# A graph-network kernel on one Trainium2 core: in the first edge phase TensorE adds the gathered rows into PSUM, and VectorE reads two constant tiles from PSUM

## The chip, the cores and the metric

The program runs on one core of one Trainium2 chip. A core has five engines that run their own instruction streams and meet at semaphores: TensorE (PE; PEld is its weight load), VectorE (DVE), ScalarE (ACT), GpSimd (POOL) and SyncE (SP, which here only issues DMAs). Matmul results land in PSUM, eight banks of 512 float32 for each of 128 partitions. The metric is the device time of one execution in microseconds. The kernel before takes 2360.56 us, the median of three runs (2356.93 to 2361.73).

## The reference

There are 6250 nodes with 96 features and 106250 edges, sorted by destination, each with 32 features. Two graph layers follow each other, each on a layer-normalized and rectified copy of x.

```python
# layer 0 (the first edge phase computes what stands up to segment_sum)
edge_input = concatenate([h[src], edge_attr])          # 96 + 32
messages = gelu(edge_input @ mW1 + mb1) @ mW2 + mb2
gates = sigmoid(gelu(edge_input @ gW1 + gb1) @ gW2 + gb2)
aggregated = segment_sum(messages * gates, dst)
update = gelu(concatenate([h, aggregated]) @ uW1 + ub1) @ uW2 + ub2
x = x + layernorm(h + update) * ln_g + ln_b
# layer 1 (the second edge phase computes the sum and the maximum)
h_mean = segment_sum(h[src], dst) / max(degree, 1)
h_max = segment_max(relu(h @ W_pool + b_pool)[src], dst)
x = x + leaky_relu(batch_norm(h @ W_self1 + h_mean @ W_neigh1)
                   + batch_norm(h @ W_self2 + h_max @ W_neigh2))
```

## The kernel before

Edges are padded to 832 tiles of 128 edges. Four tiles are a group (GROUP = 4), so each edge phase is a loop over 208 groups (NG). The loops of all engines have the same steps, and an engine works in a step on groups that lie some steps back; `step.item(k)` is the group k steps ago.

**Node work first (`prepare`).** For every node the part of the first layer's two hidden products that depends on the node alone is computed once (96 message columns and 96 gate columns, ROW0 = 192) and stored in DRAM as `table0`.

**First edge phase (`gather0`, `edges0`).** For each group:
- SP loads the group's 512 source numbers (`indices`, line 371) and its edge features (`stream`, line 374).
- POOL issues four indirect DMAs (line 495), one for each tile: they fetch the rows of `table0` for 128 sources into `rows`, a ring of four groups (RING). POOL may start a group when the group four before it has been added up.
- TensorE multiplies the edge features by the edge weights into two PSUM banks (line 752; `stream` is the loaded weight, `w_edge` moves through, 384 columns, twice).
- VectorE adds gathered rows and product, `pre = rows + ps` (line 990, 768 columns). It waits for the gathers of the group here.
- ScalarE applies gelu to the gate half and the message half of `pre` (lines 607 and 609). VectorE multiplies the gate half by `w_gate` and sums it up into one logit for each edge (line 981, four times). ScalarE takes the tanh (line 600), VectorE makes the gate of it (line 999).
- VectorE builds four matrices `onehot` (line 1009): it compares `columns`, a row 0..127 that is the same in each partition, with each edge's destination `dst_rel`, and multiplies by the edge's gate. TensorE multiplies messages and `onehot` (line 762), which sums the gated messages by destination in a window of 128 nodes, and VectorE adds the window to `sum_feat` (line 1018), interleaved one to one with the `onehot` of another group.

On TensorE a step of `edges0` is the product of group s (line 752) and then the sum of group s-2 (line 762). On VectorE it is the logits of s-1, the addition of s, the gate of s-1, and then four pairs of `onehot` of s-1 and window of s-3.

**Node update (`update`)** between the phases computes layer 0's result and writes `table1`.

**Second edge phase (`gather1`, `edges1`).** It has the same frame: POOL issues four gathers from `table1` for each group (line 543); TensorE turns the pooled part (line 838), VectorE runs a segmented maximum over it (line 1106), TensorE turns it back (line 846), ScalarE keeps the last edge of each destination (line 668), and TensorE picks these and sums the rows with matrices `onehot` (lines 830 and 854; line 1085 builds them from `columns` and `dst_rel`, without a gate). VectorE adds windows of sums and maxima (lines 1093 and 1099).

Nothing plans the order at run time. It is the order of the code on each engine's stream, and the semaphore waits in it.

## Time and profile before

| | |
|---|---|
| median of three runs | 2360.56 us |
| span of the profiled execution | 2364.9 us |
| first edge phase (first gather to last) | about 57 to 1113 us |
| node update | about 1113 to 1224 us |
| second edge phase | about 1224 to 2272 us |
| busy over the span: PE, DVE, ACT, POOL | 65%, 72%, 25%, 72% |

The profiled execution's span is the only time given for it, and it lies 0.2% above the median of the runs; what follows is worked out within that span. The span is almost wholly the two edge phases. A busy share is the time in which an engine worked; where POOL issues a gather, the work of the gather on POOL is counted, the transfer itself is not. The granted clock is TensorE's, as a share of its 2.4 GHz; it has two levels, 2.4 and 1.2 GHz, so 0.82 means that a part of the stretch ran at the lower one.

### The profile page before, as it was taken

Reading aid. Unit: us, or ns where it says so; the run is one execution under the profiler, and the core shown is the slowest. Engines: PE = TensorE matmul, PEld = TensorE weight load, DVE = VectorE, ACT = ScalarE, POOL = GpSimd, SP = SyncE. Lnnn points to the kernel's source line nnn. Section 1 sums busy time; section 2 is a strip of 40 time slices with the busy share of each in tenths; the row PEclk is TensorE's granted clock in tenths of the full one; section 3 lists DMA queues with packets and bytes.
Section 4 is the critical chain, followed back from the end, with each engine's and each line's share of the span. In section 5 each row is a group of like instructions: output and inputs, shape, how many; then the busy total and the mean of one; then the engine's idle time right before and its main releaser. Section 6 shows DMA issues by size and latency. Waiting matters only on the chain. (4 is left out here: it accounts for less than half of the span.)

```text
span 2364.9 us, 43959 instructions
## 1 busy us (share of the span) xinstructions
PE 1545.5 (65%) x8119; PEld 1147.3 (49%) x8119; DVE 1708.9 (72%) x6985; ACT 592.3 (25%) x1718; POOL 1701.0 (72%) x1794
## 2 busy tenths in 40 slices
PE   5566666666666666665776676666666666666675
PEld 4333433343343443343446666655566655566542
DVE  8777777777777777777657776777777777777767
ACT  5222222222222222222462212212221222212213
POOL 6777777777777777776457777777777777777733
PEclk8778888888888888887778888898888899988986
DMA  5333333333333333333034444444444444444421
GB/s 177 91 91 90 92 91 91 92 89 92 91 90 92 92 89 92 91 90 78 28 100 120 118 119 117 119 118 119 118 117 119 118 119 117 117 120 118 116 73 60
DMA packets 214454, 240.60 MB, mean 102 GB/s; under 512 B 97210, under 2 KB 165562, under 8 KB 214426
## 3 DMA queue, kind: packets, MB, share of 16 engines
q0 software_dynamic: 79872, 164.11, 28.0%
q1 hardware_dynamic: 134182, 76.07, 11.8%
q8 instruction: 8, 0.13, 0.0%
q14 instruction: 20, 0.16, 0.0%
q10 hardware_dynamic: 372, 0.12, 0.0%
HBM read 226.85 MB, written 13.26 MB: 102 GB/s over the span
## 5 line engine op out<-in xcount | busy, mean ns | idle before, releaser
L495 POOL DMA_INDIRECT rows<-table,indices x832 | 801.6, 964 | 258.6 <-issue 255.8
L543 POOL DMA_INDIRECT rows<-table,indices x832 | 793.2, 953 | 267.4 <-issue 243.3
L762 PE MATMUL ps<-onehot,msg 128*97 128x128 f32 x1664 | 290.4, 329 | 392.4 <-DVE sum_feat L1018 389.4
L762 PEld LDWEIGHTS ps<-onehot,msg 128*97 128x97 f32 x1664 | 234.4, 197 | 551.4 <-DVE sum_feat L1018 529.8
L668 ACT ACTIVATE ends<-ps,is_end 128x96 f32<-128x96 f32 x832 | 215.6, 342 | 829.8 <-PE ps L846 826.4
L752 PE MATMUL ps<-w_edge,stream 128*128 128x384 f32 x832 | 412.7, 633 | 0.0
L1106 DVE TENSOR_TENSOR_SCAN scanned<-stream,ps 96x512 f32<-96x512 f32 x208 | 252.8, 1215 | 198.3 <-PE ps L838 195.7
L990 DVE TENSOR_TENSOR pre<-rows,ps 128x768 f32<-128x768 f32 x208 | 198.5, 954 | 234.1 <-DMA rows<-table,indices 231.5
L838 PE MATMUL ps<-ident,rows 128*96 128x128 f32 x832 | 147.6, 305 | 278.5 <-DMA rows<-table,indices 277.7
L1085 DVE TENSOR_SCALAR onehot<-columns,dst_rel 128x128 f32<-128x128 f32 x832 | 248.8, 299 | 97.5 <-PE ps L854 91.9
L1009 DVE TENSOR_SCALAR onehot<-columns,dst_rel,gate 128x128 f32<-128x128 f32 x832 | 285.9, 344 | 31.7 <-DVE gate L999 16.3
L830 PE MATMUL ps<-onehot,ends 128*96 128x128 f32 x1664 | 256.5, 303 | 50.4 <-ACT ends L668 48.2
L854 PE MATMUL ps<-onehot,rows 128*97 128x128 f32 x1664 | 267.1, 313 | 14.0 <-DVE onehot L1085 12.0
L830 PEld LDWEIGHTS ps<-onehot,ends 128*96 128x96 f32 x1664 | 219.7, 184 | 80.6 <-ACT ends L668 40.9
L838 PEld LDWEIGHTS ps<-ident,rows 128*96 128x96 f32 x832 | 91.5, 136 | 320.0 <-DMA rows<-table,indices 246.6
L854 PEld LDWEIGHTS ps<-onehot,rows 128*97 128x97 f32 x1664 | 233.2, 196 | 19.2 <-DVE sum_feat L1093 16.0
L752 PEld LDWEIGHTS ps<-w_edge,stream 128*128 128x128 f32 x832 | 193.3, 257 | 91.4 <-issue 64.0
L1018 DVE TENSOR_TENSOR sum_feat<-sum_feat,ps 97x128 f32 x832 | 232.3, 279 | 1.9 <-PE ps L762 0.9
L1099 DVE TENSOR_TENSOR max_feat<-max_feat,ps 96x128 f32 x832 | 230.3, 277 | 2.1 <-PE ps L830 0.9
L1093 DVE TENSOR_TENSOR sum_feat<-sum_feat,ps 97x128 f32 x832 | 231.2, 278 | 0.8 <-PE ps L854 0.6
L607 ACT ACTIVATE gate_act<-pre 128x384 f32<-128x384 f32 x208 | 108.7, 523 | 367.2 <-DVE pre L990 367.2
L981 DVE CUSTOM_DVE_ANT_0 gate_act<-gate_act,w_gate 128x96 f32<-128x96 f32 x832 | 169.4, 258 | 18.7 <-issue 16.6
(112 smaller groups left out, 1211.1 us busy)
## 6 DMA issues: line engine op xcount, KB each, us to landing
stream<-same_dst SPq DMA_DIRECT2D x208, 192.0 KB
rows<-table,indices POOLq DMA_INDIRECT x1664
stream<-in_edge_attr_t SPq DMA_DIRECT2D x208, 64.0 KB, 2.1
indices<-in_src_lanes SPq DMA_DIRECT2D x416, 2.0 KB, 1.7
table<-rows SPq DMA_DIRECT2D x13, 386.0 KB, 3.4
table<-pre SPq DMA_DIRECT2D x13, 384.0 KB, 2.5
stream<-inv_degree SPq DMA_DIRECT2D x13, 192.0 KB, 2.8
out<-x_nodes SPq DMA_DIRECT2D x13, 192.0 KB, 1.9
```

The lines of the kernel that those rows point to most:

```text
L495: nc.gpsimd.indirect_dma_start(rows[:, slot, j * ROW0:(j + 1) * ROW0], None, table0[:, :], bass.IndirectOffsetOnAxis(ap=indices[:, slot, j ...
L543: nc.gpsimd.indirect_dma_start(rows[:, slot, j * ROW1:(j + 1) * ROW1], None, table1[:, :], bass.IndirectOffsetOnAxis(ap=indices[:, slot, j ...
L752: last = nc.tensor.matmul(ps[:, 2 * (slot % 2) + j, 0:2 * ROW0], stream[:, slot, 0:P], w_edge[:, 2 * j:2 * j + 2, :].rearrange("p t f -> p ...
L762: last = nc.tensor.matmul(ps[0:D + 1, 4 + slot % 2, j * P:(j + 1) * P], msg[:, slot % 2, j, :], onehot[:, slot % 2, j, :], start=True, sto ...
L830: last = nc.tensor.matmul(ps[0:D, 6 + slot % 2, j * P:(j + 1) * P], ends[:, slot % 2, j, :], onehot[:, slot, j, :], start=True, stop=True)
L838: last = nc.tensor.transpose(ps[0:D, slot % 2, j * P:(j + 1) * P], rows[:, slot, j * ROW1 + D + 1:(j + 1) * ROW1], ident[:, :])
L854: last = nc.tensor.matmul(ps[0:D + 1, 4 + slot % 2, j * P:(j + 1) * P], rows[:, slot, j * ROW1:j * ROW1 + D + 1], onehot[:, slot, j, :], s ...
L1009: last = nc.vector.tensor_scalar(onehot[:, slot % 2, j, :], columns[:, :], dst_rel[:, bass.ds(at * GROUP + j, 1)], gate[:, slot % 2, j:j + ...
L1018: nc.vector.tensor_tensor(window, window, ps[0:D + 1, 4 + slot % 2, j * P:(j + 1) * P], ALU.add)\
L1085: last = nc.vector.tensor_scalar(onehot[:, slot, j, :], columns[:, :], dst_rel[:, bass.ds(at * GROUP + j, 1)], None, ALU.is_equal)
L1093: nc.vector.tensor_tensor(window, window, ps[0:D + 1, 4 + slot % 2, j * P:(j + 1) * P], ALU.add)\
L1106: nc.vector.tensor_tensor_scan(scanned[:, slot % 2, :], stream[0:D, slot, :], ps[0:D, slot % 2, :], 0.0, ALU.mult, ALU.max).then_inc(scan_ ...
```

## The change

In the first edge phase the addition of gathered rows and product leaves VectorE. TensorE starts the product in PSUM without closing it (`stop=False`), and when the gathers of the group have landed it multiplies the gathered rows by the identity into the same banks (two more matmuls of 384 columns). ScalarE's two gelus read PSUM instead of `pre`. The waits go with it: TensorE waits for `gathered` where VectorE did; POOL's ring is released by `rows_added`, which TensorE now raises; TensorE's next product into the same banks waits for the message gelu instead of the addition.

Two constant tiles are copied to PSUM: `columns` and `w_gate` into bank 7 ahead of the first phase, `columns` into bank 3 ahead of the second. VectorE's `onehot` (both phases) and its logits read them there. Bank 3 is taken from the transposes back of the second phase, which had banks 2 and 3 in turn and now use bank 2 alone; so their wait for ScalarE is one group tighter. `pre`, `gate_act` and `msg` share one SBUF tensor.

```diff
@@ first edge phase, ScalarE
-                    z = pre[:, slot % 2, :].rearrange("p (t k f) -> p t k f", t=GROUP, k=2)
-                    wait(act, pre_added, at + 1)
+                    z = ps[:, 2 * (slot % 2):2 * (slot % 2) + 2, 0:2 * ROW0].rearrange("p b (t k f) -> p b t k f", t=2, k=2)
+                    wait(act, rows_added, at + 1)
@@ first edge phase, TensorE, product of group s
-                    wait(pe, pre_added, at - 1)
+                    wait(pe, msg_gelu, at - 1)
...
-                            w_edge[:, 2 * j:2 * j + 2, :].rearrange("p t f -> p (t f)"), start=True, stop=True)
-                    last.then_inc(pre_product, 1)
+                            w_edge[:, 2 * j:2 * j + 2, :].rearrange("p t f -> p (t f)"), start=True, stop=False)
+                    last.then_inc(edge_product, 1)
@@ first edge phase, TensorE, behind the sum of group s-2
+                if (c := step.item(0)):
+                    at, slot, turn = c
+                    wait(pe, gathered[slot], (turn + 1) * 64)
+                    for j in range(GROUP // 2):
+                        last = nc.tensor.matmul(
+                            ps[:, 2 * (slot % 2) + j, 0:2 * ROW0], ident[:, :],
+                            rows[:, slot, 2 * j * ROW0:2 * (j + 1) * ROW0], start=False, stop=True)
+                    last.then_inc(rows_added, 1)
@@ GpSimd, gather0
-                wait(pool, pre_added, at - RING + 1)
+                wait(pool, rows_added, at - RING + 1)
@@ VectorE, ahead of the first edge phase
+            dve.wait_ge(prep_stored[0], 16 * ((NCH + 1) // 2))
+            dve.wait_ge(prep_stored[1], 16 * (NCH // 2))
+            nc.vector.memset(msg[:, :, :, D:D + 1], 1.0).then_inc(sums_zero, 1)
+            columns_ps, w_gate_ps = ps[:, 7, 0:P], ps[:, 7, P:P + D]
+            dve.wait_ge(u1_ready, 2)
+            nc.vector.tensor_copy(columns_ps, columns[:, :]).then_inc(constants_placed, 1)
+            nc.vector.tensor_copy(w_gate_ps, w_gate[:, :]).then_inc(constants_placed, 1)
@@ first edge phase, VectorE
-                            out=gate_act[:, slot % 2, j, :], in0=gate_act[:, slot % 2, j, :], in1=w_gate[:, :],
+                            out=gate_act[:, slot % 2, j, :], in0=gate_act[:, slot % 2, j, :], in1=w_gate_ps,
...
-                if (c := step.item(0)):
-                    at, slot, turn = c
-                    wait(dve, gathered[slot], (turn + 1) * 64)
-                    wait(dve, pre_product, at + 1)
-                    wait(dve, msg_gelu, at - 1)
-                    nc.vector.tensor_tensor(pre[:, slot % 2, :].rearrange("p (b f) -> p b f", b=2),
-                                            rows0(slot).rearrange("p (b f) -> p b f", b=2),
-                                            ps[:, 2 * (slot % 2):2 * (slot % 2) + 2, 0:2 * ROW0], ALU.add)\
-                      .then_inc(pre_added, 1)
...
-                        last = nc.vector.tensor_scalar(onehot[:, slot % 2, j, :], columns[:, :],
+                        last = nc.vector.tensor_scalar(onehot[:, slot % 2, j, :], columns_ps,
@@ second edge phase, TensorE and VectorE
-                    wait(pe, ends_done, at - 1)
+                    wait(pe, ends_done, at)
...
-                        last = nc.tensor.transpose(ps[:, 2 + slot % 2, j * D:(j + 1) * D],
+                        last = nc.tensor.transpose(ps[:, 2, j * D:(j + 1) * D],
...
+            columns_ps = ps[:, 3, 0:P]
+            nc.vector.tensor_copy(columns_ps, columns[:, :]).then_inc(constants_placed, 1)
...
-                        last = nc.vector.tensor_scalar(onehot[:, slot, j, :], columns[:, :],
+                        last = nc.vector.tensor_scalar(onehot[:, slot, j, :], columns_ps,
```

VectorE's stream in the loop of the first edge phase, before: the end of the logits, the addition, the gate, and the first pairs of `onehot` and window (`TENSOR_LOAD` reads the window's place into registers).

```order
L981 ISA logit 128x1
L990 TENSOR_TENSOR pre<-rows,ps 128x768
L999 TENSOR_SCALAR gate<-tanh 128x4
L970 TENSOR_LOAD dst_i
L1009 TENSOR_SCALAR onehot<-columns,dst_rel,gate 128x128
L1018 ISA
L1018 TENSOR_TENSOR sum_feat<-sum_feat,ps 97x128
```

The same place after (`edge_work` is the shared tensor; `ps` in the logits and in `onehot` is bank 7).

```order
L998 ISA edge_work,logit<-edge_work,ps 128x96
L998 ISA logit 128x1
L1007 TENSOR_SCALAR gate<-tanh 128x4
L987 TENSOR_LOAD dst_i
L1017 TENSOR_SCALAR onehot<-ps,dst_rel,gate 128x128
L1026 ISA
L1026 TENSOR_TENSOR sum_feat<-sum_feat,ps 97x128
```

The addition is gone, so nothing stands between the last logit and the gate that waits for the tanh of that logit; the order of the rest is kept.

TensorE's stream in the same loop, before: product and sum in turn.

```order
L762 MATMUL ps<-onehot,msg 97x128 x4
L752 MATMUL ps<-w_edge,stream 128x384 x2
L86 REGISTER_ALU
L86 ISA
L762 MATMUL ps<-onehot,msg 97x128 x4
L86 REGISTER_ALU
L752 MATMUL ps<-w_edge,stream 128x384 x2
```

After: product of s, sum of s-2, then the rows of s, which wait for the gathers.

```order
L771 MATMUL ps<-rows,ident 128x384 x2
L754 MATMUL ps<-w_edge,stream 128x384 x2
L86 REGISTER_ALU
L86 ISA
L764 MATMUL ps<-onehot,edge_work 97x128 x4
L771 MATMUL ps<-rows,ident 128x384 x2
L86 REGISTER_ALU
L754 MATMUL ps<-w_edge,stream 128x384 x2
```

Two matmuls of 384 columns have come in for each group, and the next group's product and the sum stand in the stream behind the wait for the gathers.

## Rows read from the trace of the kernel before

**Rows 1.** The page's busy time of each engine over the span

```profile
PE 1545.5 (65%) x8119; PEld 1147.3 (49%) x8119; DVE 1708.9 (72%) x6985; ACT 592.3 (25%) x1718; POOL 1701.0 (72%) x1794
```

**Rows 2.** Busy time by stretch, first and second edge phase (stretch, length, engines, granted clock)

```profile
57.00:1113.00 1056.00, 661.48 (x2481) 411.37 (x2481) 771.82 (x3715) 256.60 (x622) 801.64 (x832) 0.82 0.36 91
1224.00:2272.00 1048.00, 708.39 (x4978) 624.86 (x4976) 754.61 (x2686) 220.08 (x835) 793.16 (x832) 0.89 0.47 118
```

**Rows 3.** POOL's waits, first edge phase (total us, times, longest us)

```profile
POOL rows L495 <- issue: 255.8, 823, 5.3
...
POOL rows L495 <- DVE pre L990: 0.3, 1, 0.3
```

**Rows 4.** POOL's gathers, first edge phase (busy us, mean ns | idle before)

```profile
L495 POOL DMA_INDIRECT rows<-table,indices x832 | 801.6, 964 | 258.6 <-issue 255.8 <-DMA indices<-in_src_lanes 2.4 <-DVE pre L990 0.3
```

**Rows 5.** POOL's gathers, second edge phase

```profile
L543 POOL DMA_INDIRECT rows<-table,indices x832 | 793.2, 953 | 267.4 <-issue 243.3 <-DMA indices<-in_src_lanes 18.4 <-PE ps L854 5.8
```

**Rows 6.** POOL's gathers from 59 to 73 us

```profile
L495 POOL DMA_INDIRECT rows<-table,indices x12 | 11.4, 949 | 3.7 <-issue 3.7
```

**Rows 7.** Timeline of POOL and VectorE, two gathers (start us, length us)

```profile
506.42 0.94 POOL L495 DMA_INDIRECT rows<-table,indices  x1 [0.30 <-issue]
...
506.62 0.35 DVE L1009 TENSOR_SCALAR onehot<-columns,dst_rel,gate 128x128 f32<-128x128 f32 x1 [0.16 <-DVE gate L999]
...
507.54 0.34 DVE L1009 TENSOR_SCALAR onehot<-columns,dst_rel,gate 128x128 f32<-128x128 f32 x1
507.67 1.02 POOL L495 DMA_INDIRECT rows<-table,indices  x1 [0.30 <-issue]
```

**Rows 8.** Timeline of VectorE, a delayed onehot

```profile
85.51 0.51 DVE L1009 TENSOR_SCALAR onehot<-columns,dst_rel,gate 128x128 f32<-128x128 f32 x1
85.76 0.28 DVE L1018 TENSOR_TENSOR sum_feat<-sum_feat,ps 97x128 f32 x1
```

**Rows 9.** VectorE's groups, first edge phase

```profile
L1009 DVE TENSOR_SCALAR onehot<-columns,dst_rel,gate 128x128 f32<-128x128 f32 x824 | 283.2, 344 | 31.3 <-DVE gate L999 15.9 <-issue 0.2
L1018 DVE TENSOR_TENSOR sum_feat<-sum_feat,ps 97x128 f32 x816 | 227.7, 279 | 0.0
L990 DVE TENSOR_TENSOR pre<-rows,ps 128x768 f32<-128x768 f32 x207 | 197.5, 954 | 231.7 <-DMA rows<-table,indices 229.1 <-PE ps L752 2.5
...
L999 DVE TENSOR_SCALAR gate<-tanh 128x4 f32<-128x4 f32 x206 | 35.3, 171 | 0.0
...
L955 DVE TENSOR_TENSOR dst_rel<-dst_rel,ps 128x416 f32<-128x416 f32 x2 | 1.1, 584 | 1.5 <-PE ps L730 1.5
```

**Rows 10.** A VectorE group of the node work

```profile
L951 DVE TENSOR_SCALAR is_end<-is_end,lane 128x832 f32<-128x832 f32 x1 | 0.7, 653 | 0.0
```

**Rows 11.** VectorE's groups, second edge phase

```profile
L1106 DVE TENSOR_TENSOR_SCAN scanned<-stream,ps 96x512 f32<-96x512 f32 x207 | 251.5, 1215 | 195.8 <-PE ps L838 193.2 <-issue 1.7
L1085 DVE TENSOR_SCALAR onehot<-columns,dst_rel 128x128 f32<-128x128 f32 x832 | 248.8, 299 | 97.5 <-PE ps L854 91.9 <-issue 4.6
```

**Rows 12.** Timeline of TensorE's sums and products at both clocks

```profile
599.93 1.11 PE L762 MATMUL ps<-onehot,msg 128*97 128x128 f32 x8 [1.18 <-DVE sum_feat L1018]
...
600.89 1.46 PE L752 MATMUL ps<-w_edge,stream 128*128 128x384 f32 x4
...
606.14 2.67 PE L752 MATMUL ps<-w_edge,stream 128*128 128x384 f32 x4
...
609.99 2.02 PE L762 MATMUL ps<-onehot,msg 128*97 128x128 f32 x8 [1.19 <-DVE sum_feat L1018]
```

**Rows 13.** Timeline of the first group's gelu, logits and tanh

```profile
71.03 0.52 ACT L607 ACTIVATE gate_act<-pre 128x384 f32<-128x384 f32 x1
...
71.59 0.26 DVE L981 CUSTOM_DVE_ANT_0 gate_act<-gate_act,w_gate 128x96 f32<-128x96 f32 x1 [1.95 <-ACT gate_act L607]
...
72.43 0.30 ACT L600 ACTIVATE tanh<-logit,b_gate 128x4 f32<-128x4 f32 x1 [0.46 <-DVE logit L981]
```

**Rows 14.** Timeline of the last group's addition

```profile
1115.02 0.96 DVE L990 TENSOR_TENSOR pre<-rows,ps 128x768 f32<-128x768 f32 x1 [2.36 <-DMA rows<-table,indices]
```

More of the change, by code:

```diff
@@ L125, in gnn @@
         stream = sb("stream", [P, RING, CHUNK])
-        pre = sb("pre", [P, 2, GROUP * ROW0])
-        gate_act = sb("gate_act", [P, 2, GROUP, D])
-        msg = sb("msg", [P, 2, GROUP, D + 1])
+        edge_work = sb("edge_work", [P, 2 * GROUP * (2 * D + 1)])
+        table_rows = edge_work[:, 0:2 * GROUP * ROW0].rearrange("p (s f) -> p s f", s=2)
+        gate_act = edge_work[:, 0:2 * GROUP * D].rearrange("p (s t f) -> p s t f", s=2, t=GROUP)
+        msg = edge_work[:, 2 * GROUP * D:].rearrange("p (s t f) -> p s t f", s=2, t=GROUP)
         logit = sb("logit", [P, 2, GROUP])
@@ L235, in gnn @@
         gathered = sems("gathered", RING)
-        pre_product = sem("pre_product")
-        pre_added = sem("pre_added")
+        edge_product = sem("edge_product")
+        rows_added = sem("rows_added")
+        constants_placed = sem("constants_placed")
         gate_gelu = sem("gate_gelu")
@@ L322, in as_column @@
             return v.rearrange("(n a) -> n a", a=1)
-        def rows0(slot):
-            return rows[:, slot, 0:GROUP * ROW0]
         def tile_rows(t):
@@ L360, in store0 @@
                     sp.dma_start(tile_rows(table0)[:, bass.ds(at * 4, 4), :],
-                                 pre[:, slot, :].rearrange("p (t f) -> p t f", f=ROW0)).then_inc(prep_stored[slot], 16)
+                                 table_rows[:, slot, :].rearrange("p (t f) -> p t f", f=ROW0))\
+                      .then_inc(prep_stored[slot], 16)
             walk_nodes(sp, 3, store0)
@@ L372, in load0 @@
                   .then_inc(index_loaded[slot], 16)
-                wait(sp, pre_product, at - RING + 1)
+                wait(sp, edge_product, at - RING + 1)
                 sp.dma_start(stream[:, slot, 0:P], edge_attr_t[:, bass.ds(at * P, P)])\
@@ L400, in _ @@
             sp.wait_ge(same_stored, 16)
-            sp.wait_ge(pre_product, NG)
+            sp.wait_ge(edge_product, NG)
             for slot in range(RING):
@@ L586, in prepare @@
                     wait(act, prep_stored[slot], turn * 16)
-                    nc.scalar.activation(pre[:, slot, :].rearrange("p (b f) -> p b f", b=2),
+                    nc.scalar.activation(table_rows[:, slot, :].rearrange("p (b f) -> p b f", b=2),
                                          ps[:, 2 + 2 * slot:4 + 2 * slot, 0:2 * ROW0], ACT.Copy).then_inc(prep_evac, 1)
@@ L603, in edges0 @@
                     at, slot, turn = c
-                    z = pre[:, slot % 2, :].rearrange("p (t k f) -> p t k f", t=GROUP, k=2)
-                    wait(act, pre_added, at + 1)
+                    z = ps[:, 2 * (slot % 2):2 * (slot % 2) + 2, 0:2 * ROW0].rearrange("p b (t k f) -> p b t k f", t=2, k=2)
+                    wait(act, rows_added, at + 1)
                     wait(act, logits_done, at - 1)
-                    nc.scalar.activation(gate_act[:, slot % 2, :, :], z[:, :, 1, :], ACT.Gelu).then_inc(gate_gelu, 1)
+                    nc.scalar.activation(gate_act[:, slot % 2, :, :].rearrange("p (b t) f -> p b t f", b=2),
+                                         z[:, :, :, 1, :], ACT.Gelu).then_inc(gate_gelu, 1)
                     wait(act, summed, at - 1)
-                    nc.scalar.activation(msg[:, slot % 2, :, 0:D], z[:, :, 0, :], ACT.Gelu).then_inc(msg_gelu, 1)
+                    nc.scalar.activation(msg[:, slot % 2, :, 0:D].rearrange("p (b t) f -> p b t f", b=2),
+                                         z[:, :, :, 0, :], ACT.Gelu).then_inc(msg_gelu, 1)
             act.wait_ge(u1_ready, 1)
@@ L667, in edges1 @@
                     for j in range(GROUP):
-                        last = nc.scalar.activation(ends[:, slot % 2, j, :], ps[:, 2 + slot % 2, j * D:(j + 1) * D],
+                        last = nc.scalar.activation(ends[:, slot % 2, j, :], ps[:, 2, j * D:(j + 1) * D],
                                                     ACT.Copy, scale=is_end[:, bass.ds(at * GROUP + j, 1)])
@@ L764, in edges0 @@
                     last.then_inc(summed, 1)
+                if (c := step.item(0)):
[6 more added lines that the diff above has]
+                    last.then_inc(rows_added, 1)
             walk_edges(pe, 2, edges0)
-            pe.wait_ge(pre_added, NG)
+            pe.wait_ge(msg_gelu, NG)
             pe.wait_ge(u1_ready, 2)
@@ L895, in _ @@
             nc.vector.memset(u_chunk[D:D + 1, :, :], 1.0).then_inc(cleared, 1)
-            nc.vector.memset(msg[:, :, :, D:D + 1], 1.0).then_inc(sums_zero, 1)
             def moments(of, to, slot, done, ready):
@@ L1065, in _ @@
             nc.vector.memset(sum_feat[:, :], 0.0).then_inc(sums_cleared, 1)
+            columns_ps = ps[:, 3, 0:P]
+            nc.vector.tensor_copy(columns_ps, columns[:, :]).then_inc(constants_placed, 1)
+            dve.wait_ge(constants_placed, 3)
             dve.wait_ge(sums_cleared, 1)
```

1 line of the change is left out of this document (added).

## The prediction, made before the changed kernel ran

> **What bounds the kernel now.** The page's busy shares come first [rows 1]: TensorE 65%, VectorE and GpSimd 72%, none of them full, and these are averages over stages. So the second view is the busy time by stretch [rows 2]: the two edge phases take 1056 and 1048 us of a span of 2364.9, and in both GpSimd is the busiest engine, with 801.6 and 793.2 us. The third is what GpSimd waits for in the first phase [rows 3]. Its idle time is put down to "issue", that is to nothing the profile shows: 823 times, with one long one of 5.3 us at the start, so 250.5 / 822 = 0.305 us each. VectorE's addition, which hands back the ring of gathered rows, is named once, with 0.3 us. GpSimd therefore issues gather behind gather and never waits for the work on them. Its own line confirms it [rows 4]: 832 gathers of 0.964 us and 832 gaps of 0.305 make 1055.8 us, the whole phase. The second phase is bound in the same way [rows 5]: 832 x (0.953 + 0.305) = 1046.7 us of 1048.
>
> So work taken from VectorE is worth nothing by itself. What counts is the length of a gather on GpSimd. The next view is the same line where VectorE has no `onehot` to build yet [rows 6]: twelve gathers of 949 ns. A mean gather is 15 ns longer in the first phase, 4 ns longer in the second. The timeline shows what lengthens it [rows 7]. The gather at 506.42 starts before the `onehot` at 506.62 and takes 0.94 us; the one at 507.67 starts while the `onehot` of 507.54 runs and takes 1.02 us. It also goes the other way [rows 8]: an `onehot` of 0.51 us, with a window addition of the usual 0.28 behind it. The group means agree [rows 9]: `onehot` 344 ns, the window addition, with as many columns, 279. Gather and `onehot` keep each other off; the window addition, which has one input in PSUM, neither waits nor delays.
>
> The Trainium skill, "SBUF — State Buffer", section "Who interferes with whom", states a mechanism for this: a VectorE instruction in a mode with two ports, or with two SBUF inputs, shares a port pair with GpSimd, and one with at most one SBUF input outside those modes does not. Rows 7 to 9 agree. By the rule all of the excess goes; the rows alone leave the first rival below open.
>
> **The change part by part.**
>
> *Constants in PSUM.* Removed is the excess over 949 ns: 832 x 15 ns = 12.5 us and 832 x 4 ns = 3.3 us, 15.8 us in all, all of it on GpSimd's path. The bounds are 0 (nothing of it is due to the input that moves) and 15.8. I take 15.8, because the nearest row, the window addition, reads PSUM and SBUF and writes SBUF as the new `onehot` will, and shows no sign of the conflict. What remains from SBUF to SBUF is the gate, 171 ns [rows 9]. It can cost between nothing and, if each delayed a gather as the `onehot` of rows 7 did (1.02 - 0.95 = 0.07 us), 208 x 0.07 = 14.6 us. I take nothing: the `onehot` at 506.62 tells of a gate that ended 0.16 us earlier and began ahead of 506.42, so a gather started in the middle of it and still took 0.94.
>
> *A slower `onehot`.* Additions from PSUM cost (954 - 584) / (768 - 416) = 1.05 ns a column [rows 9], with 584 - 416 x 1.05 = 147 ns fixed. A scalar operation from SBUF to SBUF costs (653 - 147) / 832 = 0.61 ns [rows 10]. For 128 columns the difference is 0.06 us, 0.23 us a group. The bounds are 0 and 0.28 us each, a whole window addition on top; I take 0.06, the rate of the same engine. In the second phase VectorE waits 193.2 + 91.9 us [rows 11], 1.4 us a group, which covers it, and even four times 0.28. The tighter wait there, of the transposes back, costs nothing: the pick of an earlier group stands ahead of it on TensorE and waits for the same value of `ends_done`.
>
> *The addition on TensorE.* Two matmuls of 384 columns are of the form of the product: 1.46 us at the full clock, 2.67 us at the lower level [rows 12]. With the sum (1.11 or 2.02) TensorE has 2 x 1.46 + 1.11 = 4.03 us a group, or 7.36 us wholly at the lower level, against 4 x 1.254 = 5.02 us of gathers. Behind its new wait for the gathers stand the next product and the sum of the group before. ScalarE's gelus, VectorE's windows, SP's loads of edge features and GpSimd's ring wait for these. GpSimd wants the rows of group s-4 before it starts group s, some 15 us after it issued them, so a late step is absorbed. Cost in the loop: 0, as long as TensorE keeps up on average.
>
> *VectorE without the addition.* It loses 0.954 us a group, but that filled the time of the tanh. Its loop becomes: logits up to the tanh 72.43 - 71.59 = 0.84 us, tanh 0.30 [rows 13], gate 0.17, an allowance of 0.6 for two semaphores and for the reading of the windows' places, which the views don't show and which ran behind the addition, and four pairs of `onehot` and window, (507.54 - 506.62) / 2 = 0.46 each [rows 7], with the 0.06 added 2.08 in all. That is 4.0 us, under 5.02; what hides it is the gathers. The gelu's 0.52 us stands ahead of the loop, not in it.
>
> *The ends.* The copies to PSUM run while GpSimd issues its first four gathers, which nothing can use until they land; 0. At the end of the first phase the last rows are on the path: 1.46 to 2.67 us instead of 0.96 [rows 14], so 0.5 to 1.7 more, and 0.23 for the last four `onehot` of each phase. I take 1.2 in all.
>
> Sum: -12.5 - 3.3 + 1.2 = -14.6 us. The profiled span of 2364.9 would become 2350.3. That execution lies 4.3 us above the median of the runs, 2360.56; the same difference there gives 2346 us, 0.6% less.
>
> **The rivals.**
>
> *The conflict stays.* An `onehot` still reads its destinations and gates from SBUF and writes to SBUF. The rows don't separate its operands, and if these hold off the gather, only the ends are left: 2360.6 + 1.2 = 2361.8; if half of the excess stays, 2354. Against it: the window addition has an input and its output in SBUF, and its mean stays at 279 ns. Chance 0.12.
>
> *TensorE becomes the bound (slower).* Place: the loop of the first phase. It decides when TensorE, at 4.03 us of work at full clock and 7.36 at the lower level, gets less than one group in 5.02 us, that is when under 56% of the time is at the full clock, a mean granted clock under 0.78. Now it is 0.82 [rows 2], not far from that. At a mean of 0.70 a group would take 5.53 us: 208 x 0.51 = 106 us more, 2467 us. Against it: the second phase, where TensorE has more to do (708.4 us in 1048 against 661.5 in 1056), has 0.89. Chance 0.05.
>
> The Trainium skill, "TensorE: Matmul & The Clock Gate", section "HAM oscillation — how this bites in real kernels", speaks for this rival: waits for data between bursts of matmuls bring the lower clock back each time. The mean of 0.82 in a loop that waits for gathers agrees; by that rule the new wait for gathers keeps the clock low.
>
> *VectorE's chain becomes the bound (slower).* If an `onehot` from PSUM cost 0.28 us more instead of 0.06, the loop would take 4.0 + 4 x 0.22 = 4.9 us, just under the gathers; with more than that, or with a longer way to the tanh and back, each 0.1 us over 5.02 costs 21 us in the first phase. At 0.2 us over: 2402 us. Chance 0.03.
>
> **How the numbers follow.** The forecast has 0.80, and its own range is 2341 to 2352: all of the excess gone with no loss at the ends, or two thirds of it with 2 us lost. About 0.2% (4.7 us) is what a measurement of this kernel can tell from no change. The first rival is mostly "same", a part of it (half of the excess gone) faster. So faster 0.83, same 0.09, slower 0.08. The range goes from 2341 to 2358, into the first rival; beyond it lie most of the case without any gain and the two slow ones.
>
> **What would show it.** Right: a mean gather of 947 to 950 ns in both phases with gaps of 0.305 us as before; a first phase of about 1043 us; `onehot` near 0.40 us and free of long ones; TensorE waiting for gathers in each group; a granted clock above 0.82 in the first phase. Wrong: gathers still at 964 and 953 (first rival); GpSimd waiting for TensorE's rows, with a clock under 0.78 (second); VectorE without waits for the gate's gelu and GpSimd waiting (third).

## The result

The changed kernel takes 2337.28 us, the median of four runs (2335.67 to 2340.79), beside 2358.74 us for the kernel before (four runs): a ratio of 0.9914, interval 0.9902 to 0.9926. It is faster, as forecast, but by more than forecast: 2346 us was said, with 2341 as the lower end of the range. Taken on the 2360.56 us that the prediction started from, the ratio stands for a gain of 20.3 us (17.5 to 23.1), where its sum had 14.6. That is 2340.3 us, so on its own base the forecast's range was missed by under a microsecond, and its value by 5.7 us.

The profiled execution took 2338.57 us, with a span of 2336.8. The page's first part is to be laid beside [rows 1].

```profile
PE 1651.3 (71%) x8951; PEld 1227.9 (53%) x8951; DVE 1628.4 (70%) x6780; ACT 577.8 (25%) x1718; POOL 1678.7 (72%) x1794
```

TensorE has 106 us more work, VectorE 80 us less, and neither figure is the gain: what counts is GpSimd's 22.3 us less, with the same 1794 instructions. By stretch of the changed kernel (first phase, node update, second phase; length, busy time of PE, PEld, DVE, ACT and POOL with counts, granted clock, DMA share, GB/s), beside [rows 2]:

```profile
55.70:1095.60 1039.90, 772.76 (x3309) 502.38 (x3310) 647.14 (x3512) 243.28 (x622) 786.76 (x832) 0.99 0.35 92
1095.60:1204.80 109.20, 87.70 (x341) 56.57 (x340) 72.65 (x314) 59.01 (x148) 47.55 (x66) 0.72 0.18 52
1204.80:2244.90 1040.10, 705.42 (x4978) 618.04 (x4976) 799.10 (x2683) 219.48 (x836) 786.89 (x832) 0.90 0.45 119
```

Both phases are now equally long. The granted clock of the first one has gone from 0.82 to 0.99. GpSimd's own lines in the two phases of the changed kernel (busy us, mean ns | idle before and what ended it), beside [rows 4, 5]:

```profile
L495 POOL DMA_INDIRECT rows<-table,indices x832 | 786.8, 946 | 258.4 <-issue 257.8 <-DMA indices<-in_src_lanes 0.6
...
L543 POOL DMA_INDIRECT rows<-table,indices x832 | 786.9, 946 | 266.4 <-issue 238.3 <-DMA indices<-in_src_lanes 19.0 <-PE ps L864 9.1
```

The gaps are what they were (258.4 us, nearly all "issue"); the gathers are 18 and 7 ns shorter. That is 14.8 and 6.3 us, 21.1 of the 28.1 us between the two profiled spans (2364.9 and 2336.8). The kernel is bound as before, and the bound itself has become cheaper.

The first phase's waits in the changed kernel (engine and line, what it waited for, us in total, times, longest):

```profile
PE ps L771 <- DMA rows<-table,indices: 258.3, 203, 2.2
POOL rows L495 <- issue: 257.8, 830, 5.3
DVE edge_work L998 <- ACT edge_work L607: 221.6, 203, 5.9
...
DVE onehot L1017 <- PE ps L764: 86.1, 195, 0.5
DVE gate L1007 <- ACT tanh L600: 79.4, 207, 0.4
```

TensorE waits 1.27 us in a group for the gathers, VectorE 1.09 us for the gelu and 0.38 for the tanh: both have time to spare, and GpSimd waits for neither. Last, a stretch of the timeline of the changed kernel (start, length), beside [rows 7]:

```profile
507.08 0.40 DVE L1017 TENSOR_SCALAR onehot<-ps,dst_rel,gate 128x128 f32<-128x128 f32 x1
507.29 0.94 POOL L495 DMA_INDIRECT rows<-table,indices  x1 [0.30 <-issue]
```

This gather starts in the middle of an `onehot`, the position in which it took 1.02 us before, and now takes 0.94.

### The profile page after: what moved, and what is told of

Its sections match the earlier page's. It is cut to its first block and busy times, and to the rows that moved or that the text cites. A ratio compares the mean times of both kernels' runs of the same rounds, so it can differ in the third digit from the quotient of the medians.

```text
span 2336.8 us, 45163 instructions
## 1 busy us (share of the span) xinstructions
PE 1651.3 (71%) x8951; PEld 1227.9 (53%) x8951; DVE 1628.4 (70%) x6780; ACT 577.8 (25%) x1718; POOL 1678.7 (72%) x1794
## 5 line engine op out<-in xcount | busy, mean ns | idle before, releaser
L543 POOL DMA_INDIRECT rows<-table,indices x832 | 786.9, 946 | 266.4 <-issue 238.3
L495 POOL DMA_INDIRECT rows<-table,indices x832 | 786.8, 946 | 258.4 <-issue 257.8
L771 PE MATMUL ps<-rows,ident 128*128 128x384 f32 x832 | 325.5, 514 | 261.0 <-DMA rows<-table,indices 261.0
L1017 DVE TENSOR_SCALAR onehot<-ps,dst_rel,gate 128x128 f32<-128x128 f32 x832 | 336.5, 405 | 90.3 <-PE ps L764 86.1
L1096 DVE TENSOR_SCALAR onehot<-ps,dst_rel 128x128 f32<-128x128 f32 x832 | 284.8, 343 | 88.7 <-PE ps L864 79.0
L771 PEld LDWEIGHTS ps<-rows,ident 128*128 128x128 f32 x832 | 142.1, 190 | 361.2 <-DMA rows<-table,indices 304.8
L998 DVE CUSTOM_DVE_ANT_0 edge_work<-edge_work,ps 128x96 f32<-128x96 f32 x832 | 162.0, 250 | 225.2 <-ACT edge_work L607 225.2
L754 PE MATMUL ps<-w_edge,stream 128*128 128x384 f32 x832 | 303.9, 488 | 0.0
L864 PE MATMUL ps<-onehot,rows 128*97 128x128 f32 x1664 | 263.5, 310 | 20.2 <-DVE onehot L1096 19.2
L607 ACT ACTIVATE edge_work<-ps 128x384 f32<-128x384 f32 x208 | 101.9, 490 | 672.6 <-PE ps L771 672.6
L764 PEld LDWEIGHTS ps<-onehot,edge_work 128*97 128x97 f32 x1664 | 205.7, 165 | 65.2 <-issue 36.0
L764 PE MATMUL ps<-onehot,edge_work 128*97 128x128 f32 x1664 | 217.3, 274 | 3.9 <-DVE sum_feat L1026 2.8
```

What stands on the lines that cost most here:

```text
L495: nc.gpsimd.indirect_dma_start(rows[:, slot, j * ROW0:(j + 1) * ROW0], None, table0[:, :], bass.IndirectOffsetOnAxis(ap=indices[:, slot, j ...
L543: nc.gpsimd.indirect_dma_start(rows[:, slot, j * ROW1:(j + 1) * ROW1], None, table1[:, :], bass.IndirectOffsetOnAxis(ap=indices[:, slot, j ...
L754: last = nc.tensor.matmul(ps[:, 2 * (slot % 2) + j, 0:2 * ROW0], stream[:, slot, 0:P], w_edge[:, 2 * j:2 * j + 2, :].rearrange("p t f -> p ...
L764: last = nc.tensor.matmul(ps[0:D + 1, 4 + slot % 2, j * P:(j + 1) * P], msg[:, slot % 2, j, :], onehot[:, slot % 2, j, :], start=True, sto ...
L771: last = nc.tensor.matmul(ps[:, 2 * (slot % 2) + j, 0:2 * ROW0], ident[:, :], rows[:, slot, 2 * j * ROW0:2 * (j + 1) * ROW0], start=False, ...
L864: last = nc.tensor.matmul(ps[0:D + 1, 4 + slot % 2, j * P:(j + 1) * P], rows[:, slot, j * ROW1:j * ROW1 + D + 1], onehot[:, slot, j, :], s ...
```

## The experiments

The theory: GpSimd's gathers set both phases, and the whole gain comes from the constants in PSUM, because a VectorE instruction that takes all its large inputs from SBUF (the logits, `onehot`) lengthens a gather that starts beside it. The rivals: that the gain comes from the addition's move to TensorE (less VectorE work, a higher clock), and that something else in the `onehot` or logits, its length or its place, is what counts. Ratios are to the kernel before in runs on the same chip, with 95% intervals.

### The kernel before again

No edit; it shows how far profiles of one kernel differ.

> The kernel before, unchanged, profiled a second time. Question: why did the undisturbed gather take 949 ns in the first profile of before and 946 ns in the profile of after? Theory 1 (the execution, not the kernel): an undisturbed gather here takes 946 ns too, the mean gather 960 to 962 ns in the first phase and about 950 in the second, and the stages outside the edge phases are a few us shorter than the 262.5 us (57.2 + 112.6 + 92.8) of the first profile. Theory 2 (the change lowers the undisturbed gather): 949 ns again, and 962 to 965 and 953 as before. Time within 0.2% of before either way.

Measured: 2357.32 us against 2359.29, ratio 0.9996 (0.9986 to 1.0005). Its three stretches, as above:

```profile
57.20:1111.00 1053.80, 656.88 (x2476) 414.58 (x2477) 772.06 (x3710) 256.31 (x621) 800.58 (x832) 0.83 0.36 91
1111.00:1224.60 113.60, 93.65 (x343) 60.24 (x344) 73.59 (x324) 59.65 (x149) 47.64 (x66) 0.64 0.17 51
1224.60:2269.00 1044.40, 719.77 (x4977) 636.32 (x4975) 751.28 (x2679) 220.07 (x835) 791.19 (x832) 0.88 0.47 118
```

The gathers' busy time is 1.0 and 2.0 us below that of [rows 2], in an unchanged kernel: a microsecond or two in a profile says nothing. Against the changed kernel the excess is here 13.8 + 4.3 = 18.1 us. One part of the expectation missed: outside the two phases this profile has 57.2 + 113.6 + 93.4 = 264.2 us, not a few us less than the 262.5 of the first one.

### Each half of the change alone

Constants only: the kernel before, with `columns` and `w_gate` read from PSUM in both phases; the addition stays on VectorE. The transposes back move to bank 2 with their tighter wait, as in the change.

```diff
+            columns_ps, w_gate_ps = ps[:, 7, 0:P], ps[:, 7, P:P + D]
+            nc.vector.tensor_copy(columns_ps, columns[:, :]).then_inc(constants_placed, 1)
+            nc.vector.tensor_copy(w_gate_ps, w_gate[:, :]).then_inc(constants_placed, 1)
@@ logits
-                            out=gate_act[:, slot % 2, j, :], in0=gate_act[:, slot % 2, j, :], in1=w_gate[:, :],
+                            out=gate_act[:, slot % 2, j, :], in0=gate_act[:, slot % 2, j, :], in1=w_gate_ps,
@@ onehot, first phase (second phase alike, from bank 3)
-                        last = nc.vector.tensor_scalar(onehot[:, slot % 2, j, :], columns[:, :],
+                        last = nc.vector.tensor_scalar(onehot[:, slot % 2, j, :], columns_ps,
```

> Only the constants move: columns and w_gate in PSUM in both phases, the addition of rows and product stays on VectorE. Theory 1 (the conflict of onehot and logits with the gathers is the whole gain): gathers at the undisturbed 946 to 949 ns in both phases, no long onehot, time 15 to 21 us under before, ratio 0.991 to 0.994, the same as the full change within its interval. Theory 2 (the addition on TensorE gives a part, by its clock or by freeing VectorE): ratio 0.995 to 0.998. Granted clock of the first phase stays near 0.82 in both.

Identity only: the changed kernel, with the constants read from SBUF as before (the same lines the other way round).

> Only the addition moves to TensorE; columns and w_gate are read from SBUF as before. Theory 1: gathers are lengthened again, 955 to 975 ns in the first phase (the onehots lie elsewhere against the gathers, so the share that is hit can differ) and 950 to 953 in the second; ratio 0.998 to 1.002 to before. Theory 2: granted clock near 0.99 in the first phase and a gain of its own, 5 us or more, ratio 0.995 to 0.998, seen in the stages outside the gathers.

Measured: constants only 2339.76 us, ratio 0.9919 (0.9904 to 0.9934); identity only 2349.84 us, ratio 0.9964 (0.9951 to 0.9977). GpSimd's lines, constants only (first and second phase):

```profile
L496 POOL DMA_INDIRECT rows<-table,indices x832 | 786.8, 946 | 258.4 <-issue 250.8 <-DMA indices<-in_src_lanes 7.6
...
L544 POOL DMA_INDIRECT rows<-table,indices x832 | 786.6, 945 | 267.0 <-issue 241.2 <-DMA indices<-in_src_lanes 18.5 <-PE ps L855 7.3
```

And identity only:

```profile
L495 POOL DMA_INDIRECT rows<-table,indices x832 | 796.1, 957 | 258.4 <-issue 255.1 <-DMA indices<-in_src_lanes 3.0 <-PE ps L771 0.3
...
L543 POOL DMA_INDIRECT rows<-table,indices x832 | 790.5, 950 | 267.2 <-issue 241.0 <-DMA indices<-in_src_lanes 18.5 <-PE ps L864 7.6
```

The constants alone give the gathers of the changed kernel and a time that can't be told from its time. The identity product alone is not nothing: its ratio is the one that the expectation had given to a gain of its own (0.995 to 0.998), so the theory that the whole gain comes from the constants doesn't hold for this kernel. The gathers still collide, by 5.2 us less in both phases than in the kernel before, run beside it (796.1 + 790.5 against 800.6 + 791.2). Without the addition the same instructions stand at other places beside them: 124 gathers of the first phase start while an `onehot` runs, against 148. And the stretch between the phases is shorter (110.0 us against 113.6). The halves don't add: once no gather is lengthened, there is nothing left of the first part.

### Which instructions collide

The first phase has two users of a constant, logits and `onehot`. Here the logits alone go back to SBUF, so that both of their inputs lie there:

```diff
-                            out=gate_act[:, slot % 2, j, :], in0=gate_act[:, slot % 2, j, :], in1=w_gate_ps,
+                            out=gate_act[:, slot % 2, j, :], in0=gate_act[:, slot % 2, j, :], in1=w_gate[:, :],
```

> The changed kernel with w_gate read from SBUF again in the logits (two SBUF inputs); columns stays in PSUM. Theory 1a (a VectorE instruction with two SBUF inputs also holds off a gather that starts in it): some gathers of the first phase are lengthened, those that start while a logit runs, mean 948 to 960 ns, 1 to 12 us over the changed kernel. Theory 1b (onehot alone is in conflict): gathers at 946 ns and the time of the changed kernel, ratio to before 0.990 to 0.993.

Measured: 2340.95 us, ratio 0.9922 (0.9909 to 0.9935). The time alone doesn't separate it from the changed kernel. GpSimd's two lines do:

```profile
L495 POOL DMA_INDIRECT rows<-table,indices x832 | 791.5, 951 | 258.3 <-issue 250.1 <-DMA indices<-in_src_lanes 8.2
...
L543 POOL DMA_INDIRECT rows<-table,indices x832 | 786.3, 945 | 266.6 <-issue 238.2 <-DMA indices<-in_src_lanes 20.2 <-PE ps L864 8.2
```

The first phase, which has the logits, is 4.7 us above that of the changed kernel; the second, which has none, is not. Identity only was 9.3 us above in the first phase, so about half of it is the logits' and half the `onehot`'s in that order of instructions. In the kernel before it was almost all the `onehot`'s, as the prediction had it. In its first profile the 175 gathers of the first phase that start while an `onehot` runs hold 11.1 us above the median gather, and the 199 that start while a logit runs 1.3 us; in its second profile it is 13.1 and 0.4.

In the next kernel an `onehot` of the second phase reads `columns` from SBUF again, but has a second large input, a tile of ones, in PSUM:

```diff
-                        last = nc.vector.tensor_scalar(onehot[:, slot, j, :], columns_ps,
-                                                       dst_rel[:, bass.ds(at * GROUP + j, 1)], None, ALU.is_equal)
+                        last = nc.vector.scalar_tensor_tensor(out=onehot[:, slot, j, :], in0=columns[:, :],
+                                                              scalar=dst_rel[:, bass.ds(at * GROUP + j, 1)],
+                                                              in1=ones_ps, op0=ALU.is_equal, op1=ALU.mult)
```

> The changed kernel; in the second phase onehot is made by an operation with two tensor inputs, columns from SBUF and a tile of ones from PSUM, so columns is an SBUF input again but the two-at-a-time mode is closed. Theory 1a (the conflict is that of the mode or of a second SBUF input, not of reading SBUF): gathers of the second phase at 946 ns, time within 2 us of the changed kernel. Theory 1b (any reading of columns from SBUF conflicts): 950 to 953 ns there, 3 to 6 us more.

Measured: 2337.88 us, ratio 0.991 (0.9894 to 0.9927). GpSimd's line in the second phase:

```profile
L543 POOL DMA_INDIRECT rows<-table,indices x832 | 786.4, 945 | 266.9 <-issue 240.9 <-DMA indices<-in_src_lanes 17.4 <-PE ps L864 8.5
```

It isn't the reading of SBUF as such that lengthens a gather: this `onehot` reads its 128 columns there, 832 times, and the gathers stay at 945 ns. It is the instruction whose large inputs all come from SBUF: one input in `onehot`, two in the logits. The Trainium skill, "SBUF — State Buffer", section "Who interferes with whom", states both: VectorE's modes with two ports share a port pair with GpSimd, and an instruction with two SBUF inputs contends with GpSimd instructions that read SBUF, while one with at most one SBUF input outside of these modes doesn't contend. The gathers of these two kernels (951 and 945 ns) agree.

### Extra work for VectorE

If the conflict, and not VectorE's time, is what counts, two spare copies of `onehot` in each group must cost nothing when read from PSUM, and something from SBUF. Nothing reads them. The second of the two kernels has `columns[:, :]` in the place of `columns_ps`.

```diff
+                        if j < 2:
+                            nc.vector.tensor_scalar(spare[:, j, :], columns_ps,
+                                                    dst_rel[:, bass.ds(at * GROUP + j, 1)],
+                                                    gate[:, slot % 2, j:j + 1], ALU.is_equal, ALU.mult)
```

> The changed kernel with two more operations like onehot on VectorE in each group of the first phase, results unused, columns read from PSUM: some 0.7 us more VectorE work a group. Theory 1 (VectorE's time is covered, only its use of the shared access costs): gathers at 946 ns, time within 2 us of the changed kernel, ratio to before 0.990 to 0.993. Rival (VectorE's chain of logits, tanh, gate, onehot is close to the bound): a group takes longer than 5.00 us, GpSimd waits, ratio above 0.995.

> The same two spare operations, columns read from SBUF: less VectorE time than with PSUM (some 0.55 us a group). Theory 1: gathers of the first phase are lengthened, mean 950 to 962 ns by where the two fall against a gather's start, 3 to 13 us over the kernel with spares from PSUM; second phase at 946 ns. Rival (the first phase gained by something other than where onehot reads): gathers at 946 ns, time as with spares from PSUM.

Measured: 2339.5 us, ratio 0.9913 (0.9897 to 0.993), and 2340.5 us, 0.9915 (0.9899 to 0.9932). GpSimd in the first phase, spares from PSUM:

```profile
L496 POOL DMA_INDIRECT rows<-table,indices x832 | 786.4, 945 | 258.3 <-issue 257.7 <-PE ps L772 0.3 <-DMA indices<-in_src_lanes 0.3
```

The added work, 402 ns each, 0.8 us a group, costs nothing: VectorE's time is not the bound. But the spares from SBUF hardly cost anything either (948 ns in the first phase, beside 947 in the second, which has no spares), where a longer gather was expected. The timeline of that kernel shows why:

```profile
702.55 0.34 DVE L1024 TENSOR_SCALAR spare<-columns,dst_rel,gate 128x128 f32<-128x128 f32 x1
...
702.99 0.95 POOL L496 DMA_INDIRECT rows<-table,indices  x1 [0.30 <-issue]
...
703.32 0.34 DVE L1024 TENSOR_SCALAR spare<-columns,dst_rel,gate 128x128 f32<-128x128 f32 x1
```

The first spare ends 0.10 us before the gather starts; the second runs wholly within the gather, and the gather still takes 0.95. Being at work together isn't enough. So the theory was sharpened: only the start of a gather is sensitive, and the place of the instruction decides. To test it, one spare from SBUF is put where it would lie across a start, behind the last `onehot`; the changed kernel ran beside it.

```diff
                         if j == GROUP - 1:
                             last.then_inc(onehot_done, 1)
+                            nc.vector.tensor_scalar(spare[:, :], columns[:, :],
+                                                    dst_rel[:, bass.ds(at * GROUP + j, 1)],
+                                                    gate[:, slot % 2, j:j + 1], ALU.is_equal, ALU.mult)
```

> The changed kernel with one spare operation from SBUF, behind the last onehot of a group. In the profile of the changed kernel the last onehot starts 0.50 us ahead of the next gather (median), so the spare would start about 0.18 us ahead of it, and be running when the gather starts. Theory 1 (a gather is lengthened if it starts while an operation in the two-at-a-time mode runs, and by nothing else): one gather in four is lengthened by 30 to 100 ns in about half of the groups, mean 949 to 957 ns in the first phase, 3 to 9 us; the two spares at another place, which start 0.49 and 0.97 us ahead of the next gather, cost about 1 us. Rival (position doesn't matter): half of what two spares cost, under 1 us, 946 to 947 ns.

> The changed kernel, unchanged, profiled a second time and timed beside the others. Gathers at 945 to 947 ns in both phases, the node update between the phases 105 to 111 us (113 without the addition on TensorE), ratio to before 0.990 to 0.993.

Measured: 2340.88 us, ratio 0.9932 (0.9917 to 0.9947), and 2339.25 us, 0.9926 (0.9913 to 0.994): apart by less than the intervals. In the profile, one spare a group, half of the two above, lengthens the mean gather of the first phase to 951 ns, against 946 in the second, 4.7 us in all. Its timeline has the two cases five microseconds apart:

```profile
700.61 0.34 DVE L1023 TENSOR_SCALAR spare<-columns,dst_rel,gate 128x128 f32<-128x128 f32 x1
...
700.90 0.95 POOL L496 DMA_INDIRECT rows<-table,indices  x1 [0.30 <-issue]
...
705.80 0.34 DVE L1023 TENSOR_SCALAR spare<-columns,dst_rel,gate 128x128 f32<-128x128 f32 x1
...
705.90 1.05 POOL L496 DMA_INDIRECT rows<-table,indices  x1 [0.30 <-issue]
```

A spare that is 0.29 us old when the gather starts adds nothing; one that is 0.10 us old, with 0.24 us to go, adds 0.10 us. That is what [rows 7] had shown for one pair, with an `onehot` 0.13 us old.

Running at the start is not the whole condition, though. Over the phase, the 78 gathers that start when a spare is 0.05 to 0.20 us old lie 56 ns above the median on average; the 45 that start when it is older than that, but still runs, lie less than 1 ns above it. And the kernel with two spares from SBUF has these rows:

```profile
611.59 0.94 POOL L496 DMA_INDIRECT rows<-table,indices  x1 [0.30 <-issue]
...
612.10 0.48 DVE L1024 TENSOR_SCALAR spare<-columns,dst_rel,gate 128x128 f32<-128x128 f32 x1
...
612.84 1.01 POOL L496 DMA_INDIRECT rows<-table,indices  x1 [0.30 <-issue]
612.87 0.34 DVE L1024 TENSOR_SCALAR spare<-columns,dst_rel,gate 128x128 f32<-128x128 f32 x1
```

A spare that begins 0.03 us after the start of a gather runs wholly within it, and this gather takes 1.01 us; of the 23 gathers in which a spare begins within the first 0.05 us, 8 take 0.98 us or more. So what lengthens a gather is an instruction that begins close to its start, shortly before or just behind it. One that begins 0.51 us into a gather is itself held up, to 0.48 us, and the gather is not; that costs VectorE time, of which there is enough.

### The same conflict ahead of the first gather

The traces of the kernel before and of the changed one hold a much longer case, which the change doesn't touch. In the kernel before, run again:

```profile
46.26 5.74 POOL L482 MEMSET h_feat<- 1x6656 f32 x1
...
46.36 5.85 DVE L936 COPY self_feat<-h_tile 128x384 f32<-128x384 f32 x1
```

A copy that takes 0.35 us elsewhere (at 41.54 in the same trace; 0.63 at 43.97) takes 5.85 while GpSimd fills one row of `h_feat`. In the next kernel, the changed one with this edit, ScalarE fills the row; it ran in two comparisons:

```diff
-            nc.gpsimd.memset(h_feat[D:D + 1, :], 1.0).then_inc(biases_made, 1)
@@ ScalarE, ahead of the first edge phase
+            act.wait_ge(consts_made, 4)
+            nc.scalar.activation(h_feat[D:D + 1, :], ones[D:D + 1, 0:1].to_broadcast([1, NPAD]), ACT.Copy).then_inc(biases_made, 1)
```

> The changed kernel; the row of ones in h_feat is written by ScalarE instead of GpSimd's memset of 5.74 us, during which a VectorE copy from SBUF to SBUF (128x384, ahead of the first edge phase) takes 5.85 us instead of some 0.35 to 0.6. Theory 1 (the same exclusion, here GpSimd holds off VectorE): that copy falls to 0.35 to 0.7 us and the first gather starts 1 to 4 us earlier (the stores of the table, 2.5 us to land, are next); 1 to 4 us under the changed kernel, ratio to before 0.989 to 0.991. Rival (the copy waits for something else): it stays at 5.8 us and so does the time.

> The version with the row of ones on ScalarE once more, beside the changed kernel on one chip: first gather 1 to 2 us earlier than there, 1 to 3 us faster, ratio to before 0.988 to 0.991.

Measured: 2334.31 us, ratio 0.9891 (0.9874 to 0.9907), and in a second comparison 2336.89 us, 0.9909 (0.9894 to 0.9924), beside the changed kernel's 0.9926 (0.9913 to 0.994). From the timeline of the first of these:

```profile
44.46 0.35 DVE L946 COPY self_feat<-h_tile 128x384 f32<-128x384 f32 x1
...
48.77 5.74 ACT L592 ACTIVATE h_feat<-ones 1x6656 f32<-1x6656 f32 x1
...
53.60 1.23 POOL L494 DMA_INDIRECT rows<-table,indices  x1 [9.31 <-issue]
```

The copy is back at 0.35 us, and the first gather starts at 53.6 us (54.4 in the second profile) instead of 55.3 to 55.7. That is 1 to 2 us, and the times fit it: the fastest kernel of this study, by 2.4 us where both ran side by side. The intervals overlap, so the gain in time is likely and not shown; the shorter copy and the earlier first gather are.

## Why the prediction missed, step by step

**What bounds the kernel: held.** GpSimd issues gather behind gather in both phases, 832 x (0.946 + 0.305) = 1040.8 us, and both last 1040.

**The mechanism of "Constants in PSUM": held.** The constants alone give 0.9919. The first rival (the conflict stays) would have left the gathers at 964 and 953 ns; they are at 946. The gate, still from SBUF to SBUF, was taken at nothing: the first phase, which has it, and the second, which hasn't, have the same mean. In the first profile of the kernel before the 177 gathers that start while a gate runs are no longer than the median.

**The size of that term: too small, by how much depends on the execution.** The excess was put at 15.8 us, as what lies above 949 ns, the mean of twelve undisturbed gathers [rows 6]. The two profiles of the kernel before and the two of the changed kernel make four pairs, and the drop of the gathers in them is 16.0 to 21.1 us (21.1 for the first profiles, 18.1 for the second profile of the kernel before). An undisturbed gather is not a constant at this precision. The median gather is 949 ns in the first profile of the kernel before and 946 in the second; the changed kernel's means are 945.7 and 945.8 in one profile and 947.1 and 946.9 in the other, and 945 to 947 in the phases of the other kernels where nothing disturbs them. Above the median of its own execution the excess of the kernel before is 15.7 us in the first profile and 17.7 in the second, so as an excess it was sized to within about 2 us. Most of what makes 21.1 of it is that the execution of [rows 6] was slower in all of its gathers, the undisturbed ones too: in 1664 gathers each nanosecond is 1.7 us, so 3 ns are 5.0 us. No run shows that the change removes these 5.0 us, and the prediction had already taken off 4.3 us when it went from that execution's span to the median of the runs.

**"The ends": this step failed, and by sign.** Forecast was a loss of 1.2 us, and whatever else lies outside of the two phases was put at nothing, without a reason. With the excess at its measured 18.1 us, that loss would give 16.9 us and 2343.7, inside of the range; the 20.3 us need a gain outside of the gathers. The profiles show one: the time outside of the two phases (ahead of the first gather, the node update, behind the last gather) is 263.5 and 264.2 us in the two profiles of the kernel before, and 256.8 and 253.3 in the two of the changed kernel, 6.8 to 11.0 us less. The largest part is the node update with the last rows: 109.2 us in the changed kernel's first profile, against 112.6 to 113.6 in the three profiles where VectorE adds (twice the kernel before, constants only). In the ten profiles with the addition on TensorE it is 105.7 to 110.9. How the 20.3 us divide stays open: gathers and ends of a pair of profiles add up to more (25.6 to 29.3 us between the spans) than the medians of the runs differ by, as both profiled executions of the kernel before lie above the median of its runs. The range had no room for this: its lower end was said to be all of the excess gone with no loss at the ends, which is 2360.56 - 15.8 = 2344.8 and not 2341, and a gain at the ends wasn't considered. How large the whole gain is to a microsecond stays open too: the changed kernel run again gave 0.9926, or 17.5 us, which would lie inside of the range.

At the ends, the price of the last rows was right (1.56 us in one profile of the changed kernel, 2.53 in the other); what wasn't foreseen is the rest of the stretch. The stretch between the phases in constants only, as a line of busy time with the columns as above:

```profile
1095.40:1208.30 112.90, 85.56 (x343) 56.33 (x344) 75.52 (x327) 59.66 (x149) 47.63 (x66) 0.71 0.17 51
```

And in the changed kernel, run again:

```profile
1096.60:1202.60 106.00, 83.53 (x342) 53.99 (x341) 72.83 (x314) 59.06 (x148) 47.60 (x66) 0.75 0.18 54
```

In the kernel with `columns` from SBUF beside a tile of ones in PSUM:

```profile
1094.90:1201.10 106.20, 86.93 (x342) 55.10 (x341) 73.16 (x316) 59.22 (x149) 47.51 (x66) 0.71 0.19 55
```

The mean granted clock of the stretch doesn't explain its length: 112.9 and 106.2 us both come with 0.71. Where in the stretch the lower level falls goes better with it. The 10 us that start 50 us into the stretch, in constants only:

```profile
1145.40:1155.40 10.00, 10.00 (x41) 7.27 (x41) 5.78 (x27) 6.72 (x17) 4.28 (x6) 0.60 0.13 40
```

And in the changed kernel, run again:

```profile
1146.60:1156.60 10.00, 9.09 (x51) 5.65 (x49) 8.73 (x44) 8.99 (x24) 7.68 (x12) 1.00 0.26 82
```

With the clock mostly at the lower level TensorE is busy throughout and finishes less. But one kernel with the addition on TensorE (logits from SBUF) has 0.67 there and 110.8 us in all, so that the change itself moves the lower level elsewhere is not shown. Nor do the times show those microseconds: the changed kernel's 0.9914 and 0.9926 lie on both sides of constants only, 0.9919. Of the gain of identity only (0.9964), its profile gives 5.2 us to the gathers and 3.6 to this stretch, and no run takes these apart in the time.

**"A slower `onehot`": held.** It takes 405 ns in the first phase (0.40 forecast) and 343 in the second, 61 and 44 ns more than in [rows 9, 11]; two more of them in each group cost nothing. The tighter wait of the transposes back costs nothing either: the second phase is 1040 us.

**"The addition on TensorE" and the second rival: held, and the clock went the other way from the rival's.** TensorE waits 1.27 us a group for gathers, and the loop, with more matmuls in it, has a granted clock of 0.99 where it had 0.82. Identity only has 0.99 there as well, and constants only, with the addition on VectorE, stays at 0.82. The Trainium skill, "TensorE: Matmul & The Clock Gate", section "HAM oscillation — how this bites in real kernels", tells of a loop whose wait for data is longer than the matmuls before it. Here the wait is 1.27 us beside 3.7 us of matmuls in a group, so the prediction had stretched that case to a wait of another kind.

**"VectorE without the addition" and the third rival: held.** The forecast wait for the gelu is there, 1.09 us a group.

**The base.** The 2360.56 us were the median of three runs; the medians of the same kernel in the later comparisons were 2356.57 to 2359.66. Some 2 us of the miss in microseconds are that.

The excess of the first phase was put on the `onehot` alone. In the kernel before that is nearly so, but once the addition has gone the logits take a share as large. Since the change moves both constants, this cost nothing; had it moved the addition and `columns` alone, 4.7 us of the gain would have been missing.

## What to carry to other kernels

In a loop that GpSimd's gathers bound, look at VectorE's instructions by where their inputs lie and whether they begin close to the start of a gather, not by how long they take: reading the constants from PSUM made each `onehot` of the first phase 61 ns slower and the kernel 0.8% faster. Where a gain is many small excesses over an undisturbed duration, compare within one execution, look at more than one, and multiply the uncertainty of the duration by the count. Put into the range also what the stretches outside of the loop may gain or lose. What an experiment's time can't tell apart (0.1 to 0.2% here) the mean of 832 like instructions can.

## What the runs showed of the hardware that was not expected

- Only the stretch around the start of a gather is sensitive. A `tensor_scalar` from SBUF to SBUF that begins 0.10 us before the gather makes it 1.05 us, and one that begins 0.03 us after its start can make it 1.01. One that begins 0.29 us before or 0.33 us after leaves it at 0.95. One that begins 0.51 us into the gather is itself lengthened from 0.34 to 0.48 us.
- Beside a GpSimd fill the conflict lasts as long as the fill: 5.74 us of it made a VectorE copy of 0.35 us last 5.85.
- With the addition moved to TensorE, in a loop that waits for gathers, the granted clock is 0.99 instead of 0.82, with 772.8 instead of 661.5 us of work on TensorE.
- The time from the start of the execution to the first gather was 57.2 us in both profiles of the kernel before and 53.6 to 55.7 in all others, though constants only, with 55.5, changes nothing that runs ahead of the first gather. It is left open.
